# Self attention on float32r parts, two heads to a stack tile, with a new order of maxima, shift rows and causal masking

**Trace summary.** One profiled execution on the slowest core, in us unless ns is written; L12 is line 12 of the kernel. 1 busy time (PEld: TensorE's weight loads), 2 busy tenths in 40 slices (PEclk: granted clock), 3 DMA queues, 4 the chain that ended last, 5 costly groups with the idle time before them and its releaser, 6 DMA issues. The chain is left out here.

```text
span 3086.1 us, 50035 instructions
## 1 busy us (share of the span) xinstructions
PE 2688.6 (87%) x16582; PEld 1572.1 (51%) x16582; DVE 2038.5 (66%) x4877; ACT 1757.6 (57%) x3180; POOL 320.0 (10%) x144
## 2 busy tenths in 40 slices
PE   5888799999999999999956774688887899999999
PEld 4666433333333333333335553344444788888887
DVE  3455788999888889999337774778776433333332
ACT  3554178888778888888817766556554222222222
POOL 2111100000000000000027675200000000000000
PEclk9999599999999999999968887799999899999999
DMA  5878913333333333332035433333333000000000
GB/s 211 321 286 310 257 40 68 70 76 64 61 62 62 62 62 71 69 75 47 4 121 170 134 130 123 93 80 85 79 81 97 21 28 28 27 28 27 27 4 11
DMA packets 113718, 283.30 MB, mean 92 GB/s; under 512 B 43843, under 2 KB 70515, under 8 KB 109555
## 3 DMA queue, kind: packets, MB, share of 16 engines
q1 hardware_dynamic: 108531, 266.23, 31.9%
q0 software_dynamic: 5008, 14.96, 1.5%
HBM read 165.30 MB, written 113.34 MB: 90 GB/s over the span
## 5 line engine op out<-in xcount | busy, mean ns | idle before, releaser
L1042 DVE TENSOR_REDUCE cross_mx<-psum 128x1 f32<-128x512 f32 x1536 | 960.4, 684 | 93.8 <-PE psum L840 78.6
L1018 ACT ACTIVATE cross_probs<-psum 128x512 f32<-128x512 f32 (+1 forms) x1664 | 860.8, 604 | 208.0 <-PE psum L855 206.3
L855 PE MATMUL psum<-cross_q_stack,cross_k_stack 50*128 50x512 f32 (+1 forms) x1248 | 493.7, 458 | 42.7 <-ACT cross_probs L1018 38.1
L840 PE MATMUL psum<-cross_k_stack,cross_q_stack 50*128 50x512 f32 (+1 forms) x1536 | 503.9, 418 | 0.4 <-DVE cross_mx L1042 0.4
L855 PEld LDWEIGHTS psum<-cross_q_stack,cross_k_stack 50*128 50x128 f32 (+1 forms) x1248 | 205.4, 181 | 460.9 <-ACT cross_probs L1018 392.9
L2045 ACT ACTIVATE expert_h<-psum 128x512 f32<-128x512 f32 x192 | 114.9, 599 | 444.5 <-PE psum L1971 444.4
L892 PE MATMUL psum<-cross_probs,cross_v_aug 128*17 128x512 f32 (+1 forms) x2496 | 331.0, 602 | 0.4 <-ACT cross_probs L1018 0.4
L1766 DVE CUSTOM_DVE_ANT_0 self_junk<-psum,causal_q 128x128 bf16<-128x128 f32 (+3 forms) x534 | 244.9, 487 | 67.4 <-PE psum L1637 29.1
L1749 ACT ACTIVATE self_probs<-psum 128x256 f32<-128x256 f32 (+3 forms) x512 | 196.4, 440 | 124.6 <-PE psum L1713 122.3
L840 PEld LDWEIGHTS psum<-cross_k_stack,cross_q_stack 50*128 50x128 f32 x1536 | 238.1, 188 | 9.7 <-DVE cross_mx L1042 7.0
L1637 PE MATMUL psum<-self_k_stack,self_q_stack 96*128 96x128 bf16 (+3 forms) x534 | 167.0, 321 | 35.8 <-DMA self_vs<-scratch_vs 19.0
(11 more groups left out here) (203 smaller groups left out, 4286.8 us busy)
## 6 DMA issues: line engine op xcount, KB each, us to landing
cross_k_stack<-scratch_k SPq DMA_DIRECT2D x144, 200.2 KB, 7.3
scratch_k<-prep_k_part SPq DMA_DIRECT2D x32, 801.0 KB, 9.3
scratch_q<-prep_q_stack SPq DMA_DIRECT2D x8, 2048.0 KB, 13.3
prep_mask_b<-mask POOLq DMA_DIRECT2D x9, 1601.0 KB, 7.2
scratch_v<-prep_v_aug SPq DMA_DIRECT2D x8, 1768.0 KB, 7.2
self_k_stack<-scratch_ks SPq DMA_DIRECT2D x36, 384.0 KB, 4.2
self_q_stack<-scratch_qs SPq DMA_DIRECT2D x36, 384.0 KB, 4.8
prep_ctx_sb<-ctx_t SPq DMA_DIRECT2D x8, 1601.0 KB, 16.3
```

Of the source, the lines that this page charges most:

```text
L840: last = mm(out, q_stack[g][half(e), r, t * P:(t + 1) * P], k_stack[g][half(e), r, lo:lo + w], start=not masked, stop=True, skip_group_che ...
L855: mm(bank[0:r, :], k_stack[g][half(hh), hh // 2, j * P:j * P + r], q_stack[g][half(hh), hh // 2, :], start=not masked, stop=True, skip_gro ...
L1018: act.activation(probs[0:r, step % SLOTS, hh, :], bank[0:r, :], ACT.Exp).then_inc(s_sems[1], 1)
L1042: dve.tensor_reduce(mx[:, tt * HG + 2 * pair + e, c:c + 1], bank[:, 0:WIDE], AX.X, ALU.max)\
```

**Old kernel.**

| what | value |
|---|---|
| median time of 3 runs | 3083.11 us (3078.61 to 3085.98) |
| profiled execution: time, span | 3087.73 us, 3086.1 us |
| whole span busy: PE, DVE, ACT, POOL | 2688.6, 2038.5, 1757.6, 320.0 us |
| mean granted TensorE clock | 0.94 of full speed |
| self attention, one group: from the first score of its last key tile, 2100.26 us, to the same of the next group, 2112.39 us | 12.13 us |
| self inputs, 1700 to 1850 us: PE, DVE, ACT, POOL busy | 109.35, 113.80, 104.33, 104.46 us |
| self attention, 2050 to 2300 us: PE, DVE, ACT busy | 216.80, 194.15, 146.42 us |

**Reference program.**

```python
h = _rms(x, n1_w)
q = _rms(heads(h @ wq.T), qn_w)
k = _rms(heads(h @ wk.T), kn_w)
v = heads(h @ wv.T)
scores = jnp.einsum('bhqd,bhkd->bhqk', q, k) * HD ** (-0.5)
scores = jnp.where(causal[None, None], scores, -jnp.inf)
attn = jax.nn.softmax(scores, axis=-1)
ao = jnp.einsum('bhqk,bhkd->bhqd', attn, v).transpose(0, 2, 1, 3).reshape(B, T, C) @ wo.T
```

**Change tried.** In the inputs stage queries and keys are split into two float32r parts (a rounded one and the rest) instead of three bfloat16 parts. A head takes 64 columns: three blocks of 16 for the products of parts and two columns for the shift. Two heads share one stack tile of 128 partitions, transposed in float32 as one; one ACT cast, one ACT copy and one subtraction make the parts. Stacks in DRAM are float32.

In self attention a matmul uses 50 rows in one half of the array. Maxima are computed for the group after the next, in tiles from wide to narrow. The negated maxima are two parts, transposed per pair of heads, and the pair's rows are copied by ACT at one key tile each. Scores of the next key tile and products of the last are interleaved. The causal matmul is gone: POOL zeroes the masked part of the exponentials with one affine select per key tile, and PE's products wait for it. ACT instead of DVE copies the product out of PSUM. POOL's splitting of the expert weights is spread over all key tiles. The last batch has code of its own and computes no maxima beyond the end. The rings are 3 banks for scores and 4 for maxima, instead of 4 and 3.

```diff
-        q_nat, k_nat = sb("q_nat", [P, TT, H, PARTS], BF16), sb("k_nat", [P, TT, H, PARTS], BF16)
-        q_stack, k_stack = sb("q_stack", [PARTS, H, S], BF16), sb("k_stack", [PARTS, H, S], BF16)
+        q_nat, k_nat = sb("q_nat", [P, TT, H, RH], F32R), sb("k_nat", [P, TT, H, RH], F32R)
+        q_stack, k_stack = sb("q_stack", [P, PAIRS, S], F32R), sb("k_stack", [P, PAIRS, S], F32R)
...
+            pool.memset(q_nat[:].bitcast(F32), 0.0).then_inc(setup, 1)
+            pool.memset(k_nat[:].bitcast(F32), 0.0).then_inc(setup, 1)
+            pool.wait_ge(setup, 3)
+            pool.memset(k_nat[:, :, :, SHIFT:SHIFT + 2].bitcast(F32), 1.0).then_inc(setup, 1)
...
-                subtract_parts(pool, q_part, queries[u], Q_BLOCKS, q_split, waits_apart, b)
+                pool.wait_ge(q_hi_ready, b + 1)
+                apart(pool, waits_apart)
+                pool.tensor_tensor(part(q_nat, LO_AT), queries[u], part(q_nat, HI_AT).bitcast(F32), ALU.subtract)\
+                    .then_inc(q_lo_ready, 1)
...
-                    stack_of_two(pe, ring.acquire(), src, pair, ident_b).then_inc(full, 1)
+                    bank = ring.acquire()
+                    for tt in range(TT):
+                        two = src[:, tt, 2 * pair:2 * pair + 2, :].bitcast(F32).rearrange("p h c -> p (h c)")
+                        last = tr(bank[:, tt * P:(tt + 1) * P], two, ident_f)
+                    last.then_inc(full, 1)
...
-                        bank = sr.take().bitcast(BF16)
-                        act.activation(dst[:, 2 * pair:2 * pair + 2, :],
-                                       bank[0:PARTS, :].rearrange("p (h n) -> p h n", h=2), ACT.Copy)\
-                            .then_inc(s_sems[1], 1)
+                        bank = sr.take()
+                        act.activation(dst[:, pair, :], bank[:, 0:S], ACT.Copy).then_inc(s_sems[1], 1)
...
-                for part in range(3):
-                    cast_part(act, k_part, keys[u], K_BLOCKS, part, k_split, b)
+                act.activation(part(k_nat, HI_AT), keys[u], ACT.Copy).then_inc(k_hi_ready, 1)
+                act.wait_ge(k_hi_ready, b + 1)
+                act.activation(part(k_nat, LO_AT), part(k_nat, HI_AT).bitcast(F32), ACT.Copy).then_inc(k_copied, 1)
                 if left > 0:
                     copies(sr, qk_slots[:, 1 - u], TT)
                 act.wait_ge(queries_ready, b + 1)
-                for part in range(3):
-                    cast_part(act, q_part, queries[u], Q_BLOCKS, part, q_split, b)
+                act.activation(part(q_nat, HI_AT), queries[u], ACT.Copy).then_inc(q_hi_ready, 1)
+                act.wait_ge(q_hi_ready, b + 1)
+                act.activation(part(q_nat, LAST_AT), part(q_nat, HI_AT).bitcast(F32), ACT.Copy).then_inc(q_copied, 1)
...
+    N_S, N_M = 3, 4
+    NATURAL_STEP, ROWS_STEPS = 2, (1, 2)
+    G_M, G_S = HG * TT + 1, HG * TT + 2
     M_U, S_U = NG * G_M, NG * G_S
-    M_FIRST, S_FIRST = HG * TT + 1 + SELF_AHEAD, HG - 1
+    M_FIRST, S_FIRST = 2 * HG * TT - 1, 2 + HG - 1
+    NATURAL_AT = HG * NATURAL_STEP + 1
...
+            pool.wait_ge(w_cast, len(spans))
+            piece = SPLIT_WORDS // (B * PV_STEPS)
+            for n in range(B * PV_STEPS):
+                group, j = n // TT, n % TT
+                fourth = j * HG + (sum(i < j for i in ROWS_STEPS) if group < B * NG - 1 else 0)
+                pool.wait_ge(s_sems[1], S_FIRST + group * G_S + fourth + 1 + N_S)
+                pool.affine_select(out=probs[:, j, :, 0:P], in_=probs[:, j, :, 0:P], compare_op=ALU.is_ge, fill=0.0,
+                                   base=0, pattern=[[0, HG], [1, P]], channel_multiplier=-1).then_inc(selected, 1)
+                span = slice(n * piece, (n + 1) * piece)
                 pool.tensor_tensor(w_lo[:, span], w_lo[:, span].bitcast(F32), w_hi[:, span].bitcast(F32), ALU.subtract)\
                     .then_inc(w_split, 1)
-            pool.wait_ge(w_split, len(spans))
+            pool.wait_ge(w_split, B * PV_STEPS)
...
+            def chunk(mr, g, pair, tt, e):
+                w = P * (tt + 1)
                 bank = mr.acquire()
...
+                mm(bank[:, 0:w], q_stack[half(e), 2 * g + pair, tt * P:(tt + 1) * P],
+                   k_stack[half(e), 2 * g + pair, 0:w], start=True, stop=True).then_inc(m_sems[0], 1)
+            def score(sr, g, hh, j):
+                lo, bank = P * j, sr.acquire()
+                mm(bank[:, 0:S - lo], k_stack[half(hh), 2 * g + hh // 2, lo:lo + P],
+                   q_stack[half(hh), 2 * g + hh // 2, lo:S], start=True, stop=True).then_inc(s_sems[0], 1)
+            def shift_rows(sr, groups, pair):
                 pe.wait_ge(neg_ready, groups + 1)
...
+                bank = sr.acquire()
+                for tt in range(TT):
+                    two = neg_nat[:, tt, 2 * pair:2 * pair + 2, :].bitcast(F32).rearrange("p h c -> p (h c)")
+                    last = tr(bank[:, tt * P:(tt + 1) * P], two, ident_f)
+                last.then_inc(s_sems[0], 1)
+            def rows_in_place(sr, n, groups):
+                pe.wait_ge(rows_ready, 2 * (groups + 1))
+                sr.wait_released(n)
...
+            def products(b, g, j):
+                pe.wait_ge(selected, b * PV_STEPS + (g * TT + j + 1))
                 if j == 0:
                     pe.wait_ge(pv_copied, b * NG + g + 1)
                 for hh in range(HG):
                     last = mm(pv[32 * hh:32 * hh + VW, P * j:S], vs[:, g, j, hh, :],
-                              probs[:, j % 2, hh, 0:S - P * j], start=j == 0, stop=j == TT - 1)
+                              probs[:, j, hh, 0:S - P * j], start=j == 0, stop=j == TT - 1)
                 last.then_inc(pv_done, 1)
...
+            def heads_of_batch(b, sr, mr, ending):
+                opened = 1, self_tile(TT - 1)
                 for g in range(NG):
...
                     for j in range(TT):
...
+                        last = ending and g == NG - 1
+                        score(sr, g, HG - 1, j)
+                        if opened is not None:
+                            chunk(mr, opened[0], 1, opened[1], 0)
+                        units, tt = (g + 2) % NG, self_tile(j)
+                        opened = units, tt
+                        if ending and g + 2 >= NG:
+                            opened = None
+                        if j == 0 and opened is not None:
+                            pe.wait_ge(kqv_dma[units], b * KQV + (KQV * (2 if g + 2 >= NG else 1)))
+                        if j == NATURAL_STEP:
+                            natural(mr, b * NG + g)
+                        if j == TT - 1 and not last:
+                            rows_in_place(sr, rows_at, b * NG + g + 1)
+                        after = (g, j + 1) if j < TT - 1 else ((g + 1) % NG, 0)
+                        for hh in range(HG - 1):
+                            if not (last and j == TT - 1):
+                                score(sr, after[0], hh, after[1])
+                            if opened is not None:
+                                chunk(mr, units, hh // 2, tt, 1 - hh % 2)
+                            if hh == 0:
+                                if j > 0:
+                                    products(b, g, j - 1)
+                                elif g > 0:
+                                    products(b, g - 1, TT - 1)
+                            if hh == 0 and j in ROWS_STEPS and not last:
+                                shift_rows(sr, b * NG + g + 1, ROWS_STEPS.index(j))
+                                rows_at = sr.n
+                products(b, NG - 1, TT - 1)
...
+            def rows_in(sr, g, pair):
+                bank = sr.take()
+                for e in range(2):
+                    at = slice(e * RH + SHIFT, e * RH + SHIFT + 2)
+                    act.activation(q_stack[at, 2 * g + pair, :], bank[at, 0:S], ACT.Copy)\
+                        .then_inc((rows_ready, s_sems[1])[e], 1)
+            def exps(sr, j, heads):
+                for hh in heads:
+                    bank = sr.take()
+                    act.activation(probs[:, j, hh, 0:S - P * j], bank[:, 0:S - P * j], ACT.Exp).then_inc(s_sems[1], 1)
+            def outputs(b, g, ending):
+                act.wait_ge(m_sems[0], natural_use(g - 1, b, ending))
+                act.wait_ge(pv_done, b * PV_STEPS + (g * TT + TT))
+                act.activation(o_t[:], pv, ACT.Copy).then_inc(pv_copied, 1)
...
-                        v(ins)
-                        v(dve.tensor_tensor(neg[:], neg[:], flat[:, :, part], ALU.subtract))
-                    else:
-                        ins.then_inc(neg_ready, 1)
-            def row_in(mr, g):
-                bank = mr.take().bitcast(BF16)
-                dve.tensor_copy(q_stack[PARTS:ROWS, HG * g, :], bank[PARTS:ROWS, 0:S]).then_inc(m_sems[1], 1)
+                v(dve.tensor_copy(flat[:, :, SHIFT], neg[:]))
+                dve.tensor_tensor(flat[:, :, SHIFT + 1], neg[:], flat[:, :, SHIFT].bitcast(F32), ALU.subtract)\
```

(108 more changed lines are left out.)

204 lines of the change are left out of this document (72 added, 132 removed).

**Predicted.** Self attention was taken as unsaturated, its engines waiting on each other; the inputs as then bound by two roots and DVE's squares. 3083 - 43 (self attention) - 38 (inputs) = about 3002 us, range 2960 to 3045.

**Effect.** New time over old: 1.0069, so slower.

The kernel after takes 3121.82 us (median of 20 runs, 3085.46 to 3148.90), the kernel before 3093.78 us beside it (20 runs, 3076.93 to 3112.41). The ratio is 1.0069, with a 95% interval of 1.0043 to 1.0096: slower by 0.7%, where 3002 us had been forecast. The profiled execution took 3129.83 us, its span is 3128.2 us.

A forecast was written before the change was run, and what follows sets the result against it.

The forecast's parts named there:

- The clock: Self attention: float32r matmuls priced from the cross stage, roughly 0.19 us for each of 32; PE needs 10.8 us a group.
- A group in 11 us: Self attention: earlier maxima, spread shift rows and later products take away most waits; 12.13 us becomes 11, 35 us over 32.
- The strongest way to the other side: Self attention: float32r matmuls cost their full 0.418 us without overlap; 18 us a group, kernel 3235 us; slower: chance 0.06.
- The inputs: Self inputs: fewer casts, shorter evictions end stacks some 10 us earlier; a batch takes 38 us, not 42; 38 us saved.
- The end, and the turn of a batch: Self attention's end: the last two groups no longer compute maxima, some 8 us saved.
- The causal block: Self attention: PE loses 16 causal matmuls a group, about 1 us.

**Why the prediction was wrong.**

The main cause of the outcome is TensorE's clock. In self attention the change replaced matmuls of 96 and 99 rows by ones of 50, and made PE wait for each pair of shift rows. The granted clock there fell from 0.97 to 0.67: only three of 28 whole groups ran at the full level (2.4 GHz) throughout, and six at the half level (1.2 GHz), where a group took 17.22 us in place of 12.24 us; the mean was 15.17 us. With all 128 rows in each of these matmuls, and no other edit (this leaves out the separation of the two heads of a pair), the clock stayed at 1.00 and the kernel took 3018.33 us, 2.3% under the kernel before, where the change as made is 0.7% over it. With 66 rows, at the same cost on each engine while the clock was full, the clock was 0.69 and the kernel 2.0% over. With 50 rows and the copies of the shift rows cut from 512 columns to 8 the clock was 0.92 and the kernel took 3004.78 us. In these runs the full fall thus needed both: few rows, and PE held up. The cross stage agrees: its scores use 50 rows too, PE is busy for 382.05 of 400 us there, beside products over 128 rows, and the clock is 1.00.

- *The clock.* The prediction priced every matmul at the durations of the full clock, the float32r ones by the cross stage (0.19 us for a weight load; 0.259 us measured in the mean), and did not ask whether the new matmuls would keep it. That step failed. That PE is busy most of the time, as was forecast and is recorded, was no safeguard. At the half level the records show PE busy for 94% of a group (16.14 of 17.22 us), and for 100% in the run with the causal matmuls put back, without the clock coming back for good; with 128 rows it stayed full at 87%. The Trainium skill, page "TensorE: Matmul & The Clock Gate", Part 1, puts the ratio down to how busy PE has been of late and names two states, half and full rate. The two levels agree with the windows (0.50 and 1.00); the share of time for which PE is recorded as busy does not go with the clock in these runs (94% at the half level, 87% at the full one), and the measurement decides.
- *A group in 11 us.* The prediction had a group of heads take 11 us in place of 12.13, since the new order of maxima, shift rows and products would take most waits away: 35 us. Wrong by itself, even where the clock was full: 12.24 us, as long as before (12.14). PE's work was 9.94 us, less than the 10.8 us forecast, so the float32r matmuls, two at a time in the array's halves, were not the trouble. The failed step was the waits. The new order put new ones in: ACT copies a pair's shift rows in 1.20 us, from one of only three score banks and ahead of exponentials that are due, and PE stood still for 0.80 and 0.87 us in a group at the full clock (43.3 us in all groups together). With those copies cut short a group at the full clock took 10.56 us. What made them was in the diff to be read: four copies of 512 columns a group on ACT, where before three were ACT's and one DVE's, behind a ring cut from four banks to three.
- *The strongest way to the other side.* Forecast as PE bound by float32r matmuls that don't overlap, 18 us a group. PE did come to bind, at 17.22 us, but by the clock and not by a lack of overlap; with overlap taken away as well (both heads in one half) a group at the half clock took 19.39 us.
- *The inputs.* The prediction had fewer casts and shorter evictions end the stacks some 10 us earlier, so that a turn takes 38 us in place of 42 and the tail 10 us less: 38 us. Measured 34.8 us, near in number but for the turn partly by luck. From the first root of 10.5 us to the last the trace has 285.7 us before and 261.7 us after, 24.0 us less over the seven turns (3.4 us each, for 4 forecast). In the turns shown 3.2 us of it are DVE's squares, for whose sums the root waits (5.87 us before, 2.67 after; over the stage 42.0 and 21.1 us), and the prediction gave these no gain. The end of the stacks did not hold the turn: ACT, done with them, already stood idle for 4.76 us before and now does for 10.23 us. From the last root's start to the first load of self attention there are 41.1 and 30.7 us, 10.4 us less, as forecast. That the squares ran long because of POOL's subtractions beside them is read from the traces and was not tried by itself.
- *The end, and the turn of a batch.* With 128 rows self attention took 415.8 us, 30.4 us less than before, though its inner groups were as long as before. The part that was forecast is the last two groups, which compute no maxima (some 8 us). The part that was not: the kernel before lost time in the group at each batch's turn (14.56 us in the one shown, in place of 12.14), the changed order 0.6 us (12.74 in place of 12.17). So the 3018.33 us with 128 rows, though close to the forecast of 3002, would have been no proof of it: the groups, which were to give 35 us, gave none.
- *The causal block.* That PE loses about 1 us a group by the leaving of the causal matmuls was an over-estimate: without these matmuls the kernel before had PE busy for 10.44 us in place of 10.94 and a group was 11.90 us in place of 12.14. Putting them back into the changed kernel cost 10% (3432.32 us).

What stays open: whether the clock follows the rows that a matmul names or the rows that hold data other than zeros (28 of the rows hold zeros in the run with 128), or also the values, which are other sums in that run; what part the products over 128 rows have in the cross stage's full clock; why the clock still fell in some groups with the copies cut short; and what a kernel with full rows and no waits would take.

**What to carry to other kernels.**

When a change makes matmuls use fewer rows of the array, price the stage at both levels of TensorE's clock and look at the granted clock by stage first; here a PE recorded as busy for 94% ran at half speed. In such a stage short waits of PE can be dear twice, as they were here: as time, and through the clock. A copy that moves to another engine, behind a shorter ring, has to be placed in that engine's order before its price is dropped from the sum. And where a stage got faster by as much as was forecast, look for the row that did it.

**What was not expected of the hardware.**

- With no other edit, the rows of the matmuls decided on the clock in this stage: with 66 rows it was 0.69 in the mean, with 128 rows 1.00, with PE busy for 10.62 and 10.64 us of a group at the full clock.
- Two float32r matmuls of 50 rows in the two halves of the array run side by side: at the half clock a group needs 16.14 us of PE with both halves and 19.25 us with one.
- A whole-array matmul after each half-array score undoes that: with 16 matmuls more a group, PE's recorded busy time went to 26.24 us, and the load of their weights, in the lines looked at, waited 0.44 us in "issue", that is for nothing that the profile shows.
- DVE's squares in the inputs stage, 128x512 in float32, took 2.48 us for four with no subtraction of POOL's beside them. Of later fours two began during such a subtraction (2.14 and 2.46 us), ended 0.55 us after it, and took 2.14 and 2.60 us. With one subtraction less the four take 2.67 us in place of 5.87.
